# Layernorm tail of a fused GNN and MoE kernel: six chunks, and the statistics of ten blocks on ScalarE

## The diff under test

The tail goes from eight chunks (2, 4, 4, 4, 4, 4, 2 and 1 blocks) to six (2, 4, 6, 6, 4 and 3). The first three chunks (12 blocks) are finished by ScalarE and GpSimd, the other 13 blocks by VectorE. For chunks 3 and 4 (ten blocks) ScalarE takes the statistics: a copy out of PSUM into Z with a running sum, then a square of the centred row with a running sum; VectorE centres these blocks from Z afterwards. In ScalarE's program this stands between the scaling of chunk 1 and that of chunk 2. VectorE takes chunk 5 between chunk 3 and the finishing of chunk 3. Moments and scales have a buffer for each chunk, which takes some waits out of GpSimd and VectorE. Seven pieces' residuals are issued ahead of the first expert sums instead of six. GpSimd's order is by the same loop as before: scales of chunks 0 and 1, rows of 0, scales of 2, rows of 1, scales of 3, rows of 2, scales of 4, scales of 5.

```diff
--- before.py
+++ after.py
@@ -69,11 +69,12 @@
 TURN_WINDOWS_BEFORE = 19
 EARLY_QUADS = 4
 SCALES_AFTER = {0: (3,), 2: (4,), 4: (5,)}
-TAIL = [2, 4, 4, 4, 4, 4, 2, 1]
-POOLED = 4
+TAIL = [2, 4, 6, 6, 4, 3]
+POOLED = 3
+ON_ACT = (3, 4)
 FOLDED = 3
-FIRST_PIECES = 6
-XB_CUT = 5
+FIRST_PIECES = 7
+XB_CUT = 4
 TAIL_AT = [sum(TAIL[:q]) for q in range(len(TAIL) + 1)]
 NT = len(TAIL)
 PIECES = [(b, min(b + 2, TAIL_AT[q + 1])) for q in range(NT) for b in range(TAIL_AT[q], TAIL_AT[q + 1], 2)]
@@ -369,9 +370,15 @@
         at[0] = 0
         TM = max(TAIL)
         stats3 = part(TM * 6).rearrange("p (b s) -> p b s", s=6)
-        mv3 = [part(TM * 2)[0:BT, :].rearrange("p (b s) -> p b s", s=2) for _ in range(2)]
-        rstd3 = [part(TM)[0:BT, :] for _ in range(2)]
+        mv3 = [part(TM * 2)[0:BT, :].rearrange("p (b s) -> p b s", s=2) for _ in range(NT)]
+        rstd3 = [part(TM)[0:BT, :] for _ in range(NT)]
+        row_sum3 = [part(TM)[0:BT, :] for _ in ON_ACT]
+        less_mean3 = [part(TM)[0:BT, :] for _ in ON_ACT]
         tmp3 = [part(TM)[0:BT, :] for _ in range(2)]
+
+        def dve_chunks(q):
+
+            return sum(c not in ON_ACT for c in range(q + 1))
 
         def chunk_of(lo):
             return max(q for q in range(NT) if TAIL_AT[q] <= lo)
@@ -544,6 +551,8 @@
         z_loaded = [sem(f"z_loaded{q}") for q in range(NT)]
         p_made = sem("p_made")
         moments = sem("moments")
+        act_steps = sem("act_steps")
+        act_moments = sem("act_moments")
         scale_steps = sem("scale_steps")
         scales_made = sem("scales_made")
         centred = sem("centred")
@@ -923,15 +932,14 @@
                 send(n)
             def row_scales(q):
 
-                s, n = q % 2, TAIL[q]
-                y, t0, t1 = rstd3[s][:, 0:n], tmp3[0][:, 0:n], tmp3[1][:, 0:n]
+                n = TAIL[q]
+                y, t0, t1 = rstd3[q][:, 0:n], tmp3[0][:, 0:n], tmp3[1][:, 0:n]
                 link, _ = counted_link(pool, scale_steps, 5 * q)
-                pool.wait_ge(moments, q + 1)
-                if 2 <= q < POOLED + 2:
-                    pool.wait_ge(normed, q - 1)
-                elif q >= 2:
-                    pool.wait_ge(finished, q - 1 - POOLED)
-                link(g.tensor_tensor(t0, mv3[s][:, 0:n, 1], epsr[:, TAIL_AT[q]:TAIL_AT[q] + n], ALU.add))
+                if q in ON_ACT:
+                    pool.wait_ge(act_moments, ON_ACT.index(q) + 1)
+                else:
+                    pool.wait_ge(moments, dve_chunks(q))
+                link(g.tensor_tensor(t0, mv3[q][:, 0:n, 1], epsr[:, TAIL_AT[q]:TAIL_AT[q] + n], ALU.add))
                 link(g.tensor_tensor(y, t0, mhalf[0:BT, 0:n], ALU.pow))
                 link(g.tensor_tensor(t1, y, y, ALU.mult))
                 link(g.tensor_tensor(t1, t1, t0, ALU.mult))
@@ -1191,12 +1199,35 @@
                 for b in range(lo, hi):
                     ins = a.activation(diag_r[:, b, :], ident[0:BT, 0:BT], ACT.Copy, scale=ratio[:, b:b + 1])
                 ins.then_inc(diag_r_made, 1)
+            def row_moments(k):
+
+                q = ON_ACT[k]
+                n, b0 = TAIL[q], TAIL_AT[q]
+                sums, less_mean = row_sum3[k][:, 0:n], less_mean3[k][:, 0:n]
+                for i, (lo, hi) in enumerate(PIECES):
+                    if b0 <= lo < b0 + n:
+                        act.wait_ge(p_made, i + 1)
+                        for b in range(lo, hi):
+                            ins = a.activation(Z[0:BT, b, 0, :], p_sum[i % 8][:, b - lo, :], ACT.Copy, accum_out=sums[:, b - b0:b - b0 + 1])
+                ins.then_inc(act_steps, 1)
+                act.wait_ge(act_steps, 2 * k + 1)
+                a.activation(mv3[q][:, 0:n, 0], sums, ACT.Copy, scale=1.0 / D)
+                a.activation(less_mean, sums, ACT.Copy, scale=-1.0 / (16.0 * D)).then_inc(act_steps, 1)
+                act.wait_ge(act_steps, 2 * k + 2)
+                for c in range(n):
+                    ins = a.activation(Y[0:BT, b0 + c, :], Z[0:BT, b0 + c, 0, :], ACT.Square, scale=1.0 / 16.0,
+                                       bias=less_mean[:, c:c + 1], accum_out=mv3[q][:, c, 1:2])
+                ins.then_inc(act_moments, 1)
+
             for q in range(POOLED):
+                if q == POOLED - 1:
+                    row_moments(0)
+                    row_moments(1)
                 act.wait_ge(scales_made, q + 1)
                 act.wait_ge(centred, q + 1)
                 for b in range(TAIL_AT[q], TAIL_AT[q + 1]):
                     c = b - TAIL_AT[q]
-                    ins = a.activation(Y[0:BT, b, :], Z[0:BT, b, 0, :], ACT.Copy, scale=rstd3[q % 2][:, c:c + 1])
+                    ins = a.activation(Y[0:BT, b, :], Z[0:BT, b, 0, :], ACT.Copy, scale=rstd3[q][:, c:c + 1])
                 ins.then_inc(normed, 1)
             for q in range(POOLED, NT):
                 bs = slice(TAIL_AT[q], TAIL_AT[q + 1])
@@ -2002,20 +2033,18 @@
                 ins.then_inc(diag_made, 1)
             add_beta(len(PIECES) - 1)
 
-            def finish(q):
+            def centre(q, sums):
 
                 n, b0 = TAIL[q], TAIL_AT[q]
-                dve.wait_ge(scales_made, q + 1)
-                dve.wait_ge(centred, q + 1)
                 for c in range(n):
-                    ins = v.scalar_tensor_tensor(Y[0:BT, b0 + c, :], Z[0:BT, b0 + c, 0, :], rstd3[q % 2][:, c:c + 1], xb_row(b0 + c), ALU.mult, ALU.add)
-                ins.then_inc(finished, 1)
-
-            i = 0
-            for q in range(NT):
-                s, n, b0 = q % 2, TAIL[q], TAIL_AT[q]
+                    ins = v.scalar_tensor_tensor(Z[0:BT, b0 + c, 0, :], sums[c], mv3[q][:, c, 0:1], gamma_b, ALU.subtract, ALU.mult)
+                ins.then_inc(centred, 1)
+
+            def chunk(q):
+
+                n, b0 = TAIL[q], TAIL_AT[q]
                 sums = []
-                for lo, hi in PIECES:
+                for i, (lo, hi) in enumerate(PIECES):
                     if b0 <= lo < b0 + n:
                         dve.wait_ge(p_made, i + 1)
                         if q < FOLDED:
@@ -2023,20 +2052,38 @@
                         for b in range(lo, hi):
                             sums.append(Z[0:BT, b, 0, :] if q < FOLDED else p_sum[i % 8][:, b - lo, :])
                             ins = v.bn_stats(stats3[0:BT, b - b0, :], sums[-1])
-                        i += 1
                 link(ins)
-                if q >= 2:
-                    dve.wait_ge(scales_made, q - 1)
                 for c in range(n):
-                    ins = v.bn_aggr(mv3[s][:, c, :], stats3[0:BT, c, :])
+                    ins = v.bn_aggr(mv3[q][:, c, :], stats3[0:BT, c, :])
                 ins.then_inc(moments, 1)
-                dve.wait_ge(moments, q + 1)
+                dve.wait_ge(moments, dve_chunks(q))
+                centre(q, sums)
+
+            def act_chunk(k):
+
+                q = ON_ACT[k]
+                dve.wait_ge(act_moments, k + 1)
+                centre(q, [Z[0:BT, TAIL_AT[q] + c, 0, :] for c in range(TAIL[q])])
+
+            def finish(q):
+
+                n, b0 = TAIL[q], TAIL_AT[q]
+                dve.wait_ge(scales_made, q + 1)
                 for c in range(n):
-                    ins = v.scalar_tensor_tensor(Z[0:BT, b0 + c, 0, :], sums[c], mv3[s][:, c, 0:1], gamma_b, ALU.subtract, ALU.mult)
-                ins.then_inc(centred, 1)
-                if q - 1 >= POOLED:
-                    finish(q - 1)
-            finish(NT - 1)
+                    ins = v.scalar_tensor_tensor(Y[0:BT, b0 + c, :], Z[0:BT, b0 + c, 0, :], rstd3[q][:, c:c + 1], xb_row(b0 + c), ALU.mult, ALU.add)
+                ins.then_inc(finished, 1)
+
+            chunk(0)
+            chunk(1)
+            chunk(2)
+            act_chunk(0)
+            chunk(5)
+            dve.wait_ge(centred, 4)
+            finish(3)
+            act_chunk(1)
+            dve.wait_ge(centred, NT)
+            finish(4)
+            finish(5)
 
 
 
```

## The program it belongs to

```python
sel = take_along_axis(expert_out, topk_idx[:, :, :, None], axis=2)
moe = sum(topk_w[..., None] * sel, axis=2)
y = x + moe                      # x here: the layernorm of the row
mu, var = mean(y, -1), var(y, -1)
ffn = (y - mu) / sqrt(var + EPS) * gamma + beta
return x_residual + ffn
```

## Where the time went without the edit

| | us |
|---|---|
| median of 3 runs (lowest, highest) | 510.03 (509.8, 511.45) |
| profiled execution: its time | 512.16 |
| profiled execution: its span | 510.3 |

### Its profile

One profiled execution on the slowest core, in us unless ns is written; L12 is line 12 of the kernel. 1 busy time (PEld: TensorE's weight loads), 2 busy tenths in 40 slices (PEclk: granted clock), 3 DMA queues, 4 the chain that ended last, 5 costly groups with the idle time before them and its releaser, 6 DMA issues.

```text
span 510.3 us, 14597 instructions
## 1 busy us (share of the span) xinstructions
PE 451.6 (88%) x5191; PEld 394.0 (77%) x5191; DVE 420.1 (82%) x1059; ACT 371.9 (73%) x956; POOL 301.3 (59%) x479
## 2 busy tenths in 40 slices
PE   1899879999998999999964599999999999999891
PEld 0476559899897897889853489899899998997680
DVE  4997677888979989998778778898888798784787
ACT  1565748898888988987853198888888898888320
POOL 7778003654645645655513557777777787762486
PEclk9999889999999999999985599999999999999997
DMA  8210022444544444422130123333333333322955
GB/s 274 67 32 11 1 83 85 141 132 141 143 124 141 136 124 150 119 69 85 39 106 30 54 66 107 105 109 108 115 114 97 101 103 91 103 79 77 390 182 154
DMA packets 44764, 55.99 MB, mean 110 GB/s; under 512 B 5113, under 2 KB 37689, under 8 KB 44692
## 3 DMA queue, kind: packets, MB, share of 16 engines
q1 hardware_dynamic: 37875, 39.63, 25.2%
q0 software_dynamic: 5792, 14.54, 9.4%
q10 hardware_dynamic: 1025, 0.89, 0.7%
HBM read 39.03 MB, written 17.07 MB: 110 GB/s over the span
## 4 chain that ended last, share of the span: by engine, by line
PE 49%; DVE 14%; ACT 11%; DMA 9%; POOL 7%; issue 7%; SPq 1%; ACTq 1%; DVEq 1%; POOLq 0%
PE PS L1448 14%; PE PS L1462 13%; DMA xh_tab<-arena 7%; PE PS L1235 5%; PE PS L1320 4%; PE PS L1321 4%; PE PS L1268 2%; DVE W L1603 2%; PE PS L1433 2%; ACT W L1093 2%; ACT AGG L977 2%; DMA W<-in_L_gnn_W_neigh 2%; POOL W L946 1%; ACT W L1192 1%; ACT arena L1039 1%
## 5 line engine op out<-in xcount | busy, mean ns | idle before, releaser
L1320 PE MATMUL PS<-arena,AGG 125*128 125x257 f16 (+1 forms) x625 | 147.5, 274 | 0.0
L1321 PE MATMUL PS<-arena,AGG 125*128 125x256 f16 x625 | 146.8, 272 | 0.0
L977 ACT ACTIVATE AGG<-PS 125x500 f16<-125x500 f32 (+1 forms) x175 | 91.6, 540 | 19.0 <-PE PS L1268 17.4
L1448 PE MATMUL PS<-arena,AGG 128*128 128x128 f16 (+1 forms) x1584 | 88.0, 213 | 3.3 <-ACT arena L1141 1.6
L1462 PE MATMUL PS<-AGG,arena 128*128 128x256 f16 (+1 forms) x792 | 85.4, 273 | 0.2 <-issue 0.2
L861 POOL DMA_INDIRECT z_tab<-arena,meta_of x57 | 66.8, 1172 | 31.4 <-issue 20.1
L1448 PEld LDWEIGHTS PS<-arena,AGG 128*128 128x128 f16 x1584 | 80.8, 99 | 5.4 <-ACT arena L1141 2.3
L1603 DVE TENSOR_TENSOR W<-table,arena 128x1024 f16<-128x1024 f16 x119 | 81.7, 704 | 3.5 <-PE PS L1268 3.2
L855 POOL DMA_INDIRECT arena<-xh_tab,tok_of x57 | 65.9, 1156 | 21.9 <-issue 11.0
L1151 ACT ACTIVATE arena<-PS,arena 128x128 f32<-128x128 f32 (+1 forms) x264 | 70.4, 359 | 8.9 <-PE PS L1448 5.9
L1462 PEld LDWEIGHTS PS<-AGG,arena 128*128 128x128 f16 (+1 forms) x792 | 65.3, 101 | 8.0 <-issue 0.5
(11 more groups left out here) (298 smaller groups left out, 836.6 us busy)
## 6 DMA issues: line engine op xcount, KB each, us to landing
W<-in_L_ffn_w SPq DMA_DIRECT2D x60, 256.0 KB, 3.2
W<-z_tab SPq DMA_DIRECT2D x5, 1024.0 KB, 11.6
out<-AGG SPq DMA_DIRECT2D x25, 125.0 KB
xh_tab<-arena SPq DMA_DIRECT2D x25, 125.0 KB
out<-W SPq DMA_DIRECT2D x5, 448.0 KB
AGG<-out SPq DMA_DIRECT2D x6, 224.0 KB
W<-in_x SPq DMA_DIRECT2D x3, 384.0 KB, 5.4
W<-in_x SPq DMA_DIRECT2D x2, 512.0 KB, 7.2
```

What stands on the lines that cost most here:

```text
L977: a.activation(AT[j % 2][0:BT, :, QT * GD * s:QT * GD * s + n * GD].rearrange("p h (g l) -> p h g l", l=GD), (p_A0[s % 2] if j == 0 else p ...
L1320: t.matmul(p_agg[j % 2], AT[j % 2][0:rows, h, :], HW[0:rows, h, D:HS - 1], start=(h == 0), stop=False)
L1321: ins = t.matmul(p_agg[j % 2][:, 0:D], AT[j % 2][0:BT, h, :], HW[0:BT, h, 0:D], start=False, stop=(h == NB - 1))
L1448: ins = t.matmul(p_h[s % 2][:, c * P + h * w:c * P + (h + 1) * w], w1e[:, load % 2, wa, k, c * P:(c + 1) * P], xT[:, s % 2, xa, k, h * w:( ...
```

## A guess before measuring

Before the change TensorE bound the tail, GpSimd beside it; after it, one chain: sums to 494.5, ScalarE 501.2, rows 504.7, scales 509.5, VectorE and store 513.5, against 510.3. That is 3.2 us more: 513.2 us, between 511.2 and 515.8.

## On the chip

Change in run time: +1.1%.

The changed kernel took 516.62 us (median of 4 runs, 516.06 to 517.08) against 510.74 us for the kernel before in the same comparison: slower, with a ratio of 1.0112 (95% interval 1.0089 to 1.0136), or 5.9 us. The forecast was slower by 3.2 us, 513.2, in a range that ended at 515.8.

The account below looks back on a forecast made before the run.

Parts of the forecast that it names:

- one chain: In the tail, from chunk 4's last sum at 494.5 us to the end at 513.5, against a span of 510.3.
- TensorE's start: TensorE starts in the tail at about 481.8 us, half a microsecond saved by the seventh piece.
- first fold to chunk 4's last sum: TensorE in the tail: 2.25 us, six sums of 0.87, 1.7 of residuals and four sums, ending at 494.5.
- ScalarE: statistics of chunk 4, scaling of chunk 2: ScalarE in the tail: copies, means, squares and scalings 5.9 us, plus 0.8 for writing out running sums, ending at 501.2.
- GpSimd: the rows of six blocks added: GpSimd adding chunk 2's rows: 2.35 us for four blocks, so 3.5 for six, ending at 504.7.
- GpSimd: scales of chunks 4 and 5: GpSimd after chunk 2's rows: 2.42 us for one chunk's scales, two chunks ending at 509.5.
- VectorE: last three blocks: VectorE's last work in the tail, after the scales: three blocks add 1.3 us.
- store after the last instruction: Output store at the end: now 2.4 us, some 0.3 more with three blocks, ending at 513.5.
- The condition named for no slowdown: Tail: no 1.51 us TensorE wait for VectorE, free running sums on ScalarE, last chunks' scales 1.8 us each: 510.3.

## Review

### Why the prediction had the direction and the chain, but not the size

The main cause is ScalarE's part of the change. With the statistics of chunks 3 and 4 given back to VectorE, and the rest of the change kept but for the place of chunk 5 in VectorE's program, the kernel took 510.47 us and stood level with the kernel before (ratio 1.0004, 0.9983 to 1.0026), while the change itself gave 1.0112. The greater share of the loss is the place of those statistics in ScalarE's program, ahead of the scaling of chunk 2: with that scaling moved between the statistics of chunk 3 and those of chunk 4 the ratio was 1.0040, so 0.7 of the 1.1 per cent, some 3.7 us, came back. The rest, from 1.0040 to 1.0004 or about 1.8 us, is what the statistics cost on ScalarE even there. In that run ScalarE delivered the moments of chunk 3 at 494.0 us, and GpSimd, whose program has the scales of chunk 3 first, began to add the rows of chunk 2 only at 497.1; with the statistics back on VectorE that addition began 3.3 us sooner, counted from VectorE's first fold in the tail.

The prediction said that the end would be set by one chain: chunk 4's last sum, ScalarE's statistics of chunk 4, its scaling of chunk 2, GpSimd's addition of chunk 2's rows, the scales of chunks 4 and 5, the last three blocks on VectorE, the store. The chain of waits after the change shows these steps in this order, without a gap longer than 0.4 us. The step that failed is the sum along it, in three of its terms: TensorE's start, which left out a wait for loads, the scales, and the last store. The sum gave 39.4 us from VectorE's first fold of the tail to the end, and the profile has 42.0 (36.2 before the change); a fourth term, ScalarE's, was too long and hid 1.0 us of the error by luck.

| term, us | predicted | measured |
|---|---|---|
| first fold to chunk 4's last sum | 20.4 | 21.8 |
| ScalarE: statistics of chunk 4, scaling of chunk 2 | 6.7 | 5.7 |
| GpSimd: the rows of six blocks added | 3.5 | 3.4 |
| GpSimd: scales of chunks 4 and 5 | 4.8 | 5.7 |
| VectorE: last three blocks | 1.3 | 1.3 |
| store after the last instruction | 2.7 | 4.1 |
| sum | 39.4 | 42.0 |

- **Start of the sums, 1.4 us too short.** The prediction took TensorE's start from a row in which it waited for VectorE, and let it begin 0.5 us sooner. In larger chunks another wait took that one's place: chunk 2's sums and chunk 3's start only when six blocks of Z have landed, and TensorE stood 1.01 and 0.53 us for these loads, after 0.58 us for chunk 1's. Nothing was saved: these residuals began 8.36 us after the first fold, against 8.21 before the change, and the 0.53 us came behind them. When one wait is taken away, the next one behind it, here a load, has to be looked up as well.
- **ScalarE, 1.0 us too long.** The allowance of 0.8 us for writing out running sums was too large. Each sum has a record of its own, an accumulator read of 0.19 us, which partly overlaps the next instruction: squares with a sum follow each other every 0.49 us, scalings without one every 0.40.
- **Scales, 0.9 us too short.** One chunk was priced at 2.42 us; the two took about 3.0 and 2.7, from the end of the addition at 503.9 us to the last scale at 509.6.
- **Store, 1.4 us too short.** 0.3 us was allowed for three blocks instead of one in the last chunk. The stores of 19 of the 25 blocks fell after 504 us, seven of these blocks in the last two chunks. With the store of chunk 2 left out the last store still took 3.4 us, so about 0.7 us, half of the error, goes with the crowd. With the statistics back on VectorE the earlier stores were nearly through by 504 us (DMA share 0.23 in the microsecond before), and it still took 4.07: the last two chunks are ready 1.2 us apart there, and 2.2 us apart in the changed kernel. The other half thus fits the seven blocks of the last two chunks, three before the change, but no run changed their size alone. The larger last chunks alone did not make the kernel slower: with the statistics back on VectorE, its work ended 1.3 us sooner than before the change, which nearly paid for a store 1.7 us longer.

On the scales: the row behind the 2.42 us lies beside VectorE's work out of PSUM. Later in the same profile of the kernel before, where VectorE was finishing a chunk out of SBUF, the scales of four blocks took 2.8 us:

```profile
499.63 0.47 POOL L934 TENSOR_TENSOR arena<-arena,epsr 125x4 f32<-125x4 f32 x1
...
502.23 0.20 POOL L939 TENSOR_TENSOR arena<-arena 125x4 f32<-125x4 f32 x1
```

That VectorE's work out of SBUF is what lengthens them is argued from these rows; no run tried it alone.

The three terms that were too short and the two that were too long sum to 2.6 us, the distance from the 3.2 us that were forecast to the 5.85 of the profiles. The other 0.7 us between the forecast of 513.2 and the measured 516.62 is the start from which it counted: a median of 510.03 us for the kernel before, which was 510.74 in the comparison.

The condition named for no slowdown was that TensorE's wait of 1.51 us for VectorE vanishes, running sums cost nothing and scales take 1.8 us each. The first held, though another wait came in its place, and the second nearly; the scales went the other way. By the prediction's own terms the three come to 510.5 us, not to the 510.3 that it names.

What stays open: GpSimd's own order, with the scales of chunks 4 and 5 ahead of chunk 2's row addition, was not tried, nor smaller pieces of that addition.

### What to carry to other kernels

Work that moves to an idle engine takes a place in that engine's program, and everything behind it waits for its inputs too: here the statistics of ten blocks, the last four of them summed only at 494.7 us, held up the scaling of a chunk whose data had been ready for 9 us, and through a third engine's order the end of the kernel. Before such a move, put the jobs of the receiving engine in the order in which their inputs come, and follow who waits for the job that is pushed back. That ScalarE had idle time in the tail did not make the new work free: VectorE, relieved of these statistics, stood 6.0 us for them.

### What the hardware showed that was not expected

One instruction of VectorE in `finish(3)` took 3.67 us, where the others of the line take 0.48 (engine, operation, tiles, count: shortest, median and longest ns, first and last start):

```profile
L2073 DVE SCALAR_TENSOR_TENSOR W<-W,arena,AGG x7: 472/476/3672, 499.3 to 510.0; 125x256 f32<-125x256 f32 x7
```

```profile
499.35 5.65 DVE L2073 SCALAR_TENSOR_TENSOR W<-W,arena,AGG 125x256 f32<-125x256 f32 x6
500.51 3.42 POOL L954 TENSOR_TENSOR W<-W,AGG 125x1536 f32<-125x1536 f32 x1 [3.42 <-ACT W L1230]
```

It lies across GpSimd's row addition of 3.42 us: six instructions took 5.65 us instead of 2.46, the time that the same six took where the statistics were VectorE's and the addition had ended 0.36 us before they began. GpSimd's addition was not slowed (3.42 us here, 3.44 there). The Trainium skill says in "SBUF — State Buffer", section "Who interferes with whom", that a VectorE instruction with two SBUF inputs contends with a GpSimd instruction that reads SBUF. In the section "SBUF: two separate sides" the Trainium skill says that whichever of the two starts first holds the shared ports for the whole instruction while the other fully blocks. These rows agree: the blocked instruction reads both its tensors from SBUF and waits out one GpSimd instruction in full. VectorE's centring out of PSUM beside the same addition, in the run with the statistics back on VectorE, kept its 0.4 us a block. Beside GpSimd's short operations the block is not seen: the 22 centrings that read both tensors from SBUF took 472 to 522 ns each, though a power of 1.39 us on 125x6 elements, read from SBUF by GpSimd, ran beside those of chunk 3.

```profile
494.29 1.39 POOL L943 TENSOR_TENSOR arena<-arena,mhalf 125x6 f32<-125x6 f32 x1
```

```profile
L2040 DVE SCALAR_TENSOR_TENSOR W<-W,arena x22: 472/473/522, 474.8 to 506.1; 125x256 f32<-125x256 f32 x22
```

The delay of 3.2 us is not on the chain that set the end, but it put off the store of chunk 3 to 505 us and so fed the crowd of stores.

The accumulator reads of ScalarE, and the squares they belong to (same columns):

```profile
L1211 ACT ACTIVATION_READ_ACCUMULATOR W<-PS x10: 190/194/204, 486.5 to 495.4; 125x1 f32 x10
L1218 ACT ACTIVATE W<-W,arena x10: 492/493/508, 490.9 to 497.5; 125x256 f32<-125x256 f32 x10
```

With a record of 0.19 us each, squares with a sum came every 0.49 us a block, where scalings without one came every 0.40. The 0.09 us between them is the price of the record if square and scaling cost the same otherwise, which no run compared.
